# Scores, masks and transposes on 64-row halves of TensorE

## The chip, the cores and the metric

One Trainium2 chip, all 8 cores, in two dies of four. Every core runs the same program on its own share of the work and none talks to another. The time is the device time of the slowest core in microseconds. The kernel before took a median of 196.61 us in 3 runs (196.27 to 197.05).

## The reference

One transformer layer with the norms behind its two blocks, on x of 4 sequences x 1024 rows x 128:

```python
q, k, v = (einsum('bse,hde->bhsd', x, W) + b)         # 16 heads of 64, for each of q, k, v
scores = where(causal, -inf, q @ k.T / sqrt(64))
att = softmax(scores) / sqrt(64)
z = (att @ v).reshape(b, s, 16 * 64)                  # heads and rows mixed by the reshape
x = layernorm(x + z @ proj)
# feed-forward: softmax gate over 16 experts, the best 2, silu(x Wg) * (x Wu) @ Wd, and a shared expert
x = layernorm(x + moe(x))
```

All inputs and the output are f32. The reshape of z takes it straight from (heads, rows, 64) to (rows, 1024), so 512 output rows of a sequence depend on 8 of the heads alone. That is how the work is cut: a core has one sequence and 8 heads, and gives 512 output rows.

## The kernel before

A core's 8 heads are 4 pairs (n). A pair's q and k lie transposed in SBUF, 128 partitions of which the first 64 are the first head and the last 64 the second, for 1024 rows. To keep f32 precision with one-pass f32r products, a value is split into a high part and a low remainder; a product is then hi x hi + hi x lo + lo x hi.

The attention goes in **turns**: one turn is one tile of 128 queries (`qt`, 0 to 7) of one head (`h`), 16 turns to a pair, 64 in all; g = 8 n + qt counts tiles. The causal tile `qt` has (qt + 1) x 128 keys. In each turn TensorE does, in a fixed order:

- `scores(g, h)` (L483): products into `ps_s`, which has 2 banks (1024 f32) per head. For tiles 0 to 3 of the first pair these are three products on the head's own 64 rows (L500, by the helper's L444). Everywhere else they use **stacked** copies made by DMAs (L288): `k2` has k hi on 64 partitions above k lo, `q2` has q hi (or q lo) twice, so two products over 128 rows (L506) give all four partial products. Keys past 512 take a second matmul. Then the mask: identity x mask in bf16 over 128 rows, added to the last 128 columns (L510).
- `transposes` (L513) of the probabilities of four turns back (`T_LAG` = 4): 128x128 tiles, up to four of them into a bank of `ps_t` (L524). ScalarE and VectorE empty the two banks alternately into `pt` (`copy_probs`, L678), and TensorE waits for a bank's own engine only (L521).
- `weighted_values` (L528) of two query tiles, in three parts over three turns (turns 4 gm + 8, 9, 10); its matmuls alternate between the two heads, of which the first writes PSUM partitions 0 to 63 and the second 64 to 127 (L542).
- what `M_AT` plans for that turn in the shared bank `ps_m`: v for each 128 rows (pair 0, turns 0 to 6), the next pair's q and k (L468, four groups of products of 512 columns), the output product (L549), the transpose of x1 (L558), the gate's logits.

The other engines follow in their own queues, strictly in order. VectorE in a turn: take v, the maximum of the turn's scores (L817), its share of the copies (L693), the reciprocal of the turn before (L822), then the low half of q or k (L801) and the first norm's steps. ScalarE: its copy (L691), the exponential (L715), which also sums, the high half of q or k (L706), z out of PSUM (L728). GpSimd multiplies the probabilities by the reciprocals (L339). `scores(g, h)` waits until the exponential of two turns back has freed the head's `ps_s`.

SP issues all large DMAs in one queue: the inputs (L277 to L286), then `stack` for pairs 0 and 1, later the moves of z and `stack` for pairs 2 and 3. The constants (identity, mask) are made by GpSimd in the first 3 us.

Of the kernel before, what the change touches and what calls it, by code (L numbers as in the profile page):

```python
# [16 lines left out]
F32 = mybir.dt.float32  # L17
F32R = mybir.dt.float32r
# [7 lines left out]
P = 128  # L26
# [23 lines left out]
DIRECT = QT // 2  # L50
# [21 lines left out]
T_USES = [(g, h, k0, min(k0 + 4, g % QT + 1)) for g in range(STEPS) for h in range(2) for k0 in range(0, g % QT + 1, 4)]  # L72
T_OF = {}
for _u, (_g, _h, _k0, _k1) in enumerate(T_USES):
    T_OF.setdefault((_g, _h), []).append(_u)
# [43 lines left out]
def layer(nc, d, out):  # L119
    with ExitStack() as ctx:  # L120
# [34 lines left out]
        qk = sb("qk", [P, 2, 2, S], F32R)  # L155
        qk_hi, qk_lo = qk[:, 0], qk[:, 1]
        q2 = [sb(f"q2{i}", [P, 2, 2, S], F32R) for i in range(2)]
        k2 = [sb(f"k2{i}", [P, 2, S], F32R) for i in range(2)]
# [9 lines left out]
        identb = sb("identb", [P, P], BF16)  # L168
        maskb = sb("maskb", [P, P], BF16)
# [55 lines left out]
        stacked = [sem("stacked_first"), sem("stacked_second")]  # L225
# [18 lines left out]
        def score_cols(g, h):  # L244
            return ps_s[:, h, 0:(g % QT + 1) * P]
# [10 lines left out]

        def stacked_by(n, chunk):

            return 16 * (8 * (n + 1) - (4 if chunk == 0 else 0))
# [13 lines left out]
        with nc.Block() as block:  # L273
            @block.sync
            def _(sp):
# [12 lines left out]
                def stack(n, chunk):  # L288

                    sp.wait_ge(m_freed, M_OF["qk", n, 2 * chunk + 1] + 1)  # L290
                    cols = slice(chunk * BANK, (chunk + 1) * BANK)
                    for h in range(2):
                        own = slice(h * DH, (h + 1) * DH)
                        for half in range(2):
                            to = slice(half * DH, (half + 1) * DH)
                            if n > 0 or chunk > 0:
                                sp.dma_start(q2[n % 2][to, h, :, cols].bitcast(F32), qk[own, :, 0, cols].bitcast(F32)
                                             ).then_inc(stacked[chunk], 16)
                            sp.dma_start(k2[n % 2][to, h, cols].bitcast(F32), qk[own, half, 1, cols].bitcast(F32)
                                         ).then_inc(stacked[chunk], 16)  # L300

                stack(0, 0)
                stack(0, 1)

# [6 lines left out]
                stack(1, 0)  # L311
                stack(1, 1)
                for n in range(NPAIR):
# [10 lines left out]
                    if n + 2 < NPAIR:  # L324
                        stack(n + 2, 0)
                        stack(n + 2, 1)
# [6 lines left out]
            def _(pool):  # L333
# [8 lines left out]
                def constants():  # L342
                    nc.gpsimd.memset(ident[:, :], 0.0)
                    nc.gpsimd.memset(maskb[:, :], 0.0).then_inc(blank, 1)
# [4 lines left out]
                    nc.gpsimd.affine_select(out=maskb[:, :], in_=maskb[:, :], compare_op=ALU.is_ge, fill=MASKED,  # L349
                                            base=0, pattern=[[-1, P]], channel_multiplier=1).then_inc(blank, 1)  # L350
                    pool.wait_ge(blank, 2)
                    nc.gpsimd.tensor_copy(identb[:, :], ident[:, :]).then_inc(consts, 1)
# [87 lines left out]
            def _(pe):  # L440
# [42 lines left out]
                def scores(g, h):  # L483
                    n, qt = divmod(g, QT)
                    w = (qt + 1) * P
                    rows = slice(h * DH, (h + 1) * DH)
                    tile = slice(qt * P, (qt + 1) * P)

                    at_least(pe, exp_done, 2 * g + h - 1)
                    if g == 0:  # L490

                        pe.wait_ge(m_freed, M_OF["qk", 0, 1] + 1)
                    elif n > 0 and qt == 0:
                        pe.wait_ge(stacked[0], stacked_by(n, 0))
                    elif qt == DIRECT:
                        if n == 0:
                            pe.wait_ge(stacked[0], stacked_by(n, 0))
                        pe.wait_ge(stacked[1], stacked_by(n, 1))
                    if g < DIRECT:
                        three_products(score_cols(g, h), [x[rows, 0, tile] for x in (qk_hi, qk_lo)],  # L500
                                       [x[rows, 1, 0:w] for x in (qk_hi, qk_lo)], open_end=True)
                    else:
                        for i in range(2):
                            for c0 in range(0, w, BANK):
                                c1 = min(c0 + BANK, w)
                                nc.tensor.matmul(score_cols(g, h)[:, c0:c1], q2[n % 2][:, h, i, tile],  # L506
                                                 k2[n % 2][:, h, c0:c1], start=i == 0, stop=i == 1 and c1 < w)
                    if g == 0 and h == 0:
                        pe.wait_ge(consts, 1)
                    nc.tensor.matmul(score_cols(g, h)[:, w - P:w], identb[:, :], maskb[:, :], start=False,  # L510
                                     stop=True).then_inc(scores_done, 1)

                def transposes(g, h):  # L513

                    pe.wait_ge(probs_done, 2 * g + h + 1)
                    for u in T_OF[g, h]:
                        if u < 2:

                            pe.wait_ge(m_freed, M_OF["qk", 0, 3] + 1)
# [545 lines left out]
```

## Time and profile before

| | us |
|---|---|
| median of 3 runs | 196.61 |
| the profiled execution | 197.04 |
| its span, slowest core (192.9 to 195.5 over the cores) | 195.5 |
| TensorE busy (matmuls) | 179.8 |
| TensorE busy with weight loads | 130.5 |
| VectorE busy | 119.6 |
| ScalarE busy | 106.5 |
| GpSimd busy | 81.5 |

"PE" is TensorE's matmuls and "PEld" its weight loads, which can run beside them. A busy engine is one with an instruction in flight, and matmuls are pipelined: the time from one start to the next is shorter than one matmul's duration. In the rows below a number after L is a line of the kernel, "out<-in" the tiles written and read, "x" a count, and what stands behind "<-" at a row's end is who ended the idle time before it. Where a helper issues an operation, the line is the helper's, and the tile tells which it is.

### The profile page before, as it was taken

Reading aid. Unit: us, or ns where it says so; the run is one execution under the profiler, and the core shown is the slowest. Engines: PE = TensorE matmul, PEld = TensorE weight load, DVE = VectorE, ACT = ScalarE, POOL = GpSimd, SP = SyncE. Lnnn points to the kernel's source line nnn. Section 1 sums busy time; section 2 is a strip of 40 time slices with the busy share of each in tenths; the row PEclk is TensorE's granted clock in tenths of the full one; section 3 lists DMA queues with packets and bytes.
Section 4 is the critical chain, followed back from the end, with each engine's and each line's share of the span. In section 5 each row is a group of like instructions: output and inputs, shape, how many; then the busy total and the mean of one; then the engine's idle time right before and its main releaser. Section 6 shows DMA issues by size and latency. Waiting matters only on the chain.

```text
span 195.5 us, 4504 instructions; the slowest of 8 cores (192.9 to 195.5 us)
## 1 busy us (share of the span) xinstructions
PE 179.8 (92%) x1228; PEld 130.5 (67%) x1228; DVE 119.6 (61%) x316; ACT 106.5 (54%) x244; POOL 81.5 (42%) x121
## 2 busy tenths in 40 slices
PE   6299999999999999999999999989998999988780
PEld 2166667767756776775677677657765879988570
DVE  0359877857555766745576685656785335626773
ACT  0534447877556757756576785556576624425300
POOL 6392523544352544513243455987588000000033
PEclk9999999999999999999999999999999999999999
DMA  4978992680862780086179007713000004000010
GB/s 103 280 218 193 222 192 76 126 196 5 184 142 63 168 202 3 0 160 167 48 167 218 4 0 147 179 33 78 5 0 0 3 0 107 5 0 0 0 30 27
DMA packets 18583, 18.32 MB, mean 94 GB/s; under 512 B 9984, under 2 KB 11904, under 8 KB 18560
## 3 DMA queue, kind: packets, MB, share of 16 engines
q1 hardware_dynamic: 18272, 17.77, 39.1%
q10 hardware_dynamic: 288, 0.27, 0.7%
q8 instruction: 11, 0.18, 0.4%
q14 instruction: 12, 0.10, 0.3%
HBM read 4.14 MB, written 0.26 MB: 23 GB/s over the span
## 4 chain that ended last, share of the span: by engine, by line
PE 82%; issue 5%; DVE 5%; DMA 2%; ACT 2%; POOL 2%; POOLq 0%; SPq 0%; DVEq 0%; ACTq 0%
PE ps_s L506 20%; PE ps_z L542 19%; PE ps_t L524 16%; PE ps_s L444 8%; PE ps_m L444 6%; PE ps_m L554 4%; PE ps_s L510 3%; DMA raw<-xT 2%; PE ps_z L444 1%; POOL rstd L414 1%; PE ps_s L460 1%; PE ps_t L628 1%; PE ps_t L460 1%; DVE probs L915 1%; ACT bv L746 1%
## 5 line engine op out<-in xcount | busy, mean ns | idle before, releaser
L339 POOL TENSOR_SCALAR probs<-probs,rinv 128x128 f32<-128x128 f32 (+7 forms) x64 | 47.7, 746 | 66.6 <-DVE rinv L822 66.6
L817 DVE TENSOR_REDUCE negmax<-ps_s 128x1 f32<-128x128 f32 (+7 forms) x64 | 48.4, 755 | 33.1 <-PE ps_s L510 32.8
L715 ACT ACTIVATE probs<-ps_s,negmax 128x128 f32<-128x128 f32 (+7 forms) x64 | 47.6, 744 | 24.2 <-DVE negmax L817 23.5
L506 PE MATMUL ps_s<-k,q 128*128 128x512 f32 (+3 forms) x176 | 45.4, 368 | 0.9 <-ACT probs L715 0.7
L524 PE MATMUL ps_t<-ident,probs 128*128 128x128 f32 x288 | 42.8, 275 | 0.8 <-ACT pt L691 0.5
L542 PE MATMUL ps_z<-pt,v 128*64 128x256 f32 (+1 forms) x320 | 40.2, 371 | 0.6 <-DVE pt L693 0.4
L506 PEld LDWEIGHTS ps_s<-k,q 128*128 128x128 f32 x176 | 28.5, 189 | 14.2 <-issue 11.4
L691 ACT COPY pt<-ps_t 128x512 f32<-128x512 f32 (+3 forms) x48 | 25.6, 533 | 22.7 <-PE ps_t L524 22.5
L524 PEld LDWEIGHTS ps_t<-ident,probs 128*128 128x128 f32 x288 | 30.9, 141 | 2.0 <-issue 1.5
L693 DVE COPY pt<-ps_t 128x128 f32<-128x128 f32 (+3 forms) x48 | 23.3, 485 | 8.4 <-PE ps_t L524 8.3
L542 PEld LDWEIGHTS ps_z<-pt,v 128*64 128x64 f32 x320 | 19.9, 136 | 12.4 <-issue 6.8
L411 POOL TENSOR_TENSOR veps<-mv,epst 128x1 f32<-128x1 f32 x8 | 1.5, 190 | 37.2 <-DVE mv L834 19.2
L444 PE MATMUL ps_s<-xn,split 128*128 128x256 f32 x108 | 15.3, 288 | 0.6 <-DVE probs L915 0.6
L444 PE MATMUL ps_m<-split 128*128 128x512 f32 x48 | 15.1, 423 | 0.0
L510 PE MATMUL ps_s<-maskb,identb 128*128 128x128 bf16 x64 | 14.7, 230 | 0.0
L444 PEld LDWEIGHTS ps_s<-xn,split 128*128 128x128 f32 x108 | 13.6, 188 | 1.2 <-issue 1.1
L510 PEld LDWEIGHTS ps_s<-maskb,identb 128*128 128x128 bf16 x64 | 6.1, 96 | 10.6 <-issue 9.1
L715 ACT ACTIVATION_READ_ACCUMULATOR probs<-ps_s,negmax 128x1 f32 x64 | 12.5, 195 | 0.0
L822 DVE RECIPROCAL rinv<-rowsum 128x1 f32<-128x1 f32 x64 | 9.8, 153 | 0.0
L444 PEld LDWEIGHTS ps_m<-split 128*128 128x128 f32 x48 | 7.8, 190 | 1.8 <-issue 1.2
L728 ACT COPY zt<-ps_z 128x256 f32<-128x256 f32 x16 | 5.9, 366 | 4.2 <-PE ps_z L542 3.8
L554 PE MATMUL ps_m<-pw,zs 128*128 128x128 f32 x64 | 7.9, 276 | 0.0
(120 smaller groups left out, 183.3 us busy)
## 6 DMA issues: line engine op xcount, KB each, us to landing
q<-qk SPq DMA_DIRECT2D x28, 256.0 KB, 4.1
k<-qk SPq DMA_DIRECT2D x32, 128.0 KB, 3.8
zs<-zt SPq DMA_DIRECT2D x16, 128.0 KB, 2.4
raw<-w_gate_up SPq DMA_DIRECT2D x2, 512.0 KB, 6.0
pw<-proj SPq DMA_DIRECT2D x1, 512.0 KB, 8.5
wd<-w_down SPq DMA_DIRECT2D x1, 512.0 KB, 8.1
raw<-w_qk SPq DMA_DIRECT2D x1, 384.0 KB, 6.6
raw<-xT ACTq DMA_DIRECT2D x1, 256.0 KB, 4.4
```

Source lines behind the costliest of these rows:

```text
L339: nc.gpsimd.tensor_scalar(row, row, rinv[:, h, g % RING:g % RING + 1], SCALE, ALU.mult, ALU.mult).then_inc(probs_done, 1)
L444: last = nc.tensor.matmul(bank, a[x], b[y], start=i == 0, stop=i == 2 and not open_end)
L506: nc.tensor.matmul(score_cols(g, h)[:, c0:c1], q2[n % 2][:, h, i, tile], k2[n % 2][:, h, c0:c1], start=i == 0, stop=i == 1 and c1 < w)
L510: nc.tensor.matmul(score_cols(g, h)[:, w - P:w], identb[:, :], maskb[:, :], start=False, stop=True).then_inc(scores_done, 1)
L524: last = nc.tensor.transpose(ps_t[:, u % 2, (kt - k0) * P:(kt - k0 + 1) * P], probs[:, h, g % RING, kt * P:(kt + 1) * P], ident[:, :])
L542: last = nc.tensor.matmul(ps_z[h * DH:(h + 1) * DH, i0 * P:2 * P], v[:, kt, cols], pt[:, h, gm % 2, kt, i0:2, :].rearrange("p i q -> p (i ...
L554: last = nc.tensor.matmul(ps_m[:, 0:E], zs[:, q].rearrange("p h r -> p (h r)"), pw[:, q, :], start=q == 0, stop=q == HP - 1)
L691: nc.scalar.copy(dst, src).then_inc(evac_act, 1)
L693: nc.vector.tensor_copy(dst, src).then_inc(evac_dve, 1)
L715: nc.scalar.activation(probs[:, h, g % RING, 0:w], score_cols(g, h), ACT.Exp, bias=negmax[:, h, g % RING:g % RING + 1], accum_out=rowsum[: ...
L817: nc.vector.tensor_reduce(negmax[:, h, g % RING:g % RING + 1], score_cols(g, h), AX.X, ALU.max, negate=True).then_inc(max_done, 1)
L822: nc.vector.reciprocal(rinv[:, h, g % RING:g % RING + 1], rowsum[:, h, g % RING:g % RING + 1]).then_inc(rinv_done, 1)
```

## The change

- Scores never use stacked copies. They are three products over 64 rows each, and the two row halves of TensorE get alternate matmuls.
  - Tiles 0 to 3 (`scores_of_pair`): both heads are computed in the even turn, head 0 on rows 0 to 63 into its bank g % 2, head 1 on rows 64 to 127 into its own bank g % 2. The odd turn has no scores.
  - Tiles 4 to 7 (`scores_of_head`): one head per turn. The first half of its keys is done on its rows 0 to 63 into one bank, the second half on rows 64 to 127 into the other bank. For that `kq` holds k and q with the two heads' halves swapped, made by DMAs (`swap_heads`): k for all rows, q only for rows 512 to 1023. The first wait for it is at tile 4 of a pair.
- The mask is two 64-row bf16 matmuls, one with rows in place and one with a swapped copy (`hide`) that two DMAs make behind the input DMAs and before the first `swap_heads`.
- A transpose of 128x128 becomes two of 64 rows: the first 64 queries into bank 0 of `ps_t`, the other 64 into bank 1. A group is now all tiles of both heads (tiles 0 to 3, in the odd turn) or of one head (tiles 4 to 7). ScalarE always empties bank 0, VectorE bank 1, and the next group waits for both copies of the group before.
- At the first turn of pairs 1 to 3 the transposes come before the scores, and those scores wait for all exponentials of the pair before.
- `qk` is double: pair n writes half n % 2.
- The maximum and the exponential read a score tile in two segments for tiles 4 to 7.

```diff
-T_USES = [(g, h, k0, min(k0 + 4, g % QT + 1)) for g in range(STEPS) for h in range(2) for k0 in range(0, g % QT + 1, 4)]
+for _g in range(STEPS):
+    for _h in range(2):
+        if _g % QT >= HALF or _h == 1:
+            T_USES.append((_g, [_h] if _g % QT >= HALF else [0, 1]))
...
+                def swap_heads(n, chunk):
+                    if n > 1:
+                        sp.wait_ge(scores_done, 2 * QT * (n - 1))
+                    sp.wait_ge(m_freed, M_OF["qk", n, 2 * chunk + 1] + 1)
+                    cols = slice(chunk * BANK, (chunk + 1) * BANK)
+                    kinds = slice(1 - chunk, 2)
+                    for h in range(2):
+                        own, other = slice(h * DH, (h + 1) * DH), slice((1 - h) * DH, (2 - h) * DH)
+                        sp.dma_start(kq[other, n % 2, :, kinds, cols].bitcast(F32),
+                                     qk[own, n % 2, :, kinds, cols].bitcast(F32)).then_inc(swapped, 16)
+                sp.wait_ge(consts, 1)
+                for half in range(2):
+                    own, other = slice(half * DH, (half + 1) * DH), slice((1 - half) * DH, (2 - half) * DH)
+                    sp.dma_start(hide[other, 1], hide[own, 0]).then_inc(hide_swapped, 16)
...
+                def scores_of_pair(g):
+                    at_least(pe, exp_done, 2 * g if qt == 0 else 2 * g - 2)
+                    pe.wait_ge(m_freed, M_OF["qk", n, 1] + 1)
+                    for i, (x, y) in enumerate(((hi, hi), (hi, lo), (lo, hi))):
+                        for h in range(2):
+                            nc.tensor.matmul(score_tile(g, h), x[rows[h], 0, qt * P:(qt + 1) * P],
+                                             y[rows[h], 1, 0:w], start=i == 0, stop=False)
+                    if g == 0:
+                        pe.wait_ge(hide_swapped, 32)
+                    for version in range(2):
+                        for h in range(2):
+                            hide_future(score_tile(g, h)[:, w - P:w], h, version)
+                def scores_of_head(g, h):
+                    pe.wait_ge(exp_done, 2 * g + h - 1)
+                    if qt == HALF:
+                        pe.wait_ge(m_freed, M_OF["qk", n, 3] + 1)
+                        pe.wait_ge(swapped, 64 * (n + 1))
+                    for i, (x, y) in enumerate(((0, 0), (0, 1), (1, 0))):
+                        for s in range(2):
+                            nc.tensor.matmul(ps_s[:, h, s * BANK:s * BANK + half],
+                                             source[s][rows[s], x, 0, qt * P:(qt + 1) * P],
+                                             source[s][rows[s], y, 1, s * half:(s + 1) * half],
+                                             start=i == 0, stop=i == 2 and s == 0)
+                    for version in range(2):
+                        hide_future(ps_s[:, h, BANK + half - P:BANK + half], 1, version)
...
+                    at_least(pe, evac_act, u)
+                    at_least(pe, evac_dve, u)
+                    for head in T_USES[u][1]:
+                        for kt in range(g % QT + 1):
+                            for half in range(2):
+                                rows = slice(half * DH, (half + 1) * DH)
+                                last = nc.tensor.transpose(ps_t[:, half, at:at + DH],
+                                                           probs[rows, head, g % RING, kt * P:(kt + 1) * P],
+                                                           ident[rows, rows])
...
                 for turn in range(LAST_TURN):
+                    late = turn > 0 and turn % (2 * QT) == 0
+                    if turn < TURNS and not late:
+                        scores(turn)
                     if turn >= T_LAG:
                         transposes(*divmod(turn - T_LAG, 2))
+                    if turn < TURNS and late:
+                        scores(turn)
```

## Rows read from the trace of the kernel before

**Rows 1.** The page: busy time by engine, and the granted clock in 40 slices.

```profile
PE 179.8 (92%) x1228; PEld 130.5 (67%) x1228; DVE 119.6 (61%) x316; ACT 106.5 (54%) x244; POOL 81.5 (42%) x121
...
PEclk9999999999999999999999999999999999999999
```

**Rows 2.** The page: the chain that ended last, share of the span by line.

```profile
PE ps_s L506 20%; PE ps_z L542 19%; PE ps_t L524 16%; PE ps_s L444 8%; PE ps_m L444 6%; PE ps_m L554 4%; PE ps_s L510 3%; DMA raw<-xT 2%; PE ps_z L444 1%; POOL rstd L414 1%; PE ps_s L460 1%; PE ps_t L628 1%; PE ps_t L460 1%; DVE probs L915 1%; ACT bv L746 1%
```

**Rows 3.** TensorE's waits: us in total, times, longest; the longest of the attention.

```profile
PE ps_s L506 <- ACT probs L715: 0.7, 1, 0.7
```

**Rows 4.** Timeline of TensorE, pair 2: start, duration, operation; turn 0, turn 14, next turn 0.

```profile
79.58 0.33 PE L506 MATMUL ps_s<-k,q 128*128 128x128 f32 x2
...
109.17 1.09 PE L506 MATMUL ps_s<-k,q 128*128 128x512 f32 x4
110.10 0.23 PE L510 MATMUL ps_s<-maskb,identb 128*128 128x128 bf16 x1
110.17 0.83 PE L524 MATMUL ps_t<-ident,probs 128*128 128x128 f32 x6
110.92 0.87 PE L542 MATMUL ps_z<-pt,v 128*64 128x256 f32 x8
...
114.19 0.33 PE L506 MATMUL ps_s<-k,q 128*128 128x128 f32 x2
```

**Rows 5.** Matmuls by line and shape: count, busy us and mean ns, idle before.

```profile
L524 PE MATMUL ps_t<-ident,probs 128*128 128x128 f32 x288 | 42.8, 275 | 0.8 <-ACT pt L691 0.5
L542 PE MATMUL ps_z<-pt,v 128*64 128x256 f32 x256 | 35.8, 393 | 0.6 <-DVE pt L693 0.4
L506 PE MATMUL ps_s<-k,q 128*128 128x512 f32 x92 | 33.7, 432 | 0.9 <-ACT probs L715 0.7
...
L506 PE MATMUL ps_s<-k,q 128*128 128x128 f32 x28 | 5.9, 244 | 0.0
```

**Rows 6.** Weight loads by line and shape, the same columns.

```profile
L524 PEld LDWEIGHTS ps_t<-ident,probs 128*128 128x128 f32 x288 | 30.9, 141 | 2.0 <-issue 1.5
L506 PEld LDWEIGHTS ps_s<-k,q 128*128 128x128 f32 x176 | 28.5, 189 | 14.2 <-issue 11.4
L542 PEld LDWEIGHTS ps_z<-pt,v 128*64 128x64 f32 x320 | 19.9, 136 | 12.4 <-issue 6.8
...
L444 PEld LDWEIGHTS ps_s<-qk 64*128 64x128 f32 x24 | 3.6, 189 | 3.3 <-issue 3.2
```

**Rows 7.** Timeline of TensorE, pair 0: a v product, a 64-row score tile, its mask.

```profile
23.36 0.86 PE L444 MATMUL ps_z<-split 128*128 128x512 f32 x3
24.16 0.96 PE L444 MATMUL ps_s<-qk 64*128 64x512 f32 x3
25.05 0.23 PE L510 MATMUL ps_s<-maskb,identb 128*128 128x128 bf16 x1
```

**Rows 8.** Timeline of VectorE, turns 14 and 15 of pair 2.

```profile
111.91 0.15 DVE L822 RECIPROCAL rinv<-rowsum 128x1 f32<-128x1 f32 x1
111.98 0.73 DVE L801 SCALAR_TENSOR_TENSOR qk<-ps_m,bqs,qk 128x512 fp32r<-128x512 f32 x1
112.63 0.73 DVE L838 TENSOR_SCALAR x<-x1pre,mv,rstd 128x128 f32<-128x128 f32 x1
113.27 1.21 DVE L817 TENSOR_REDUCE negmax<-ps_s 128x1 f32<-128x1024 f32 x1
```

**Rows 9.** VectorE and ScalarE by line and shape, columns as in rows 5.

```profile
L693 DVE COPY pt<-ps_t 128x384 f32<-128x384 f32 x12 | 6.7, 555 | 4.2 <-PE ps_t L524 4.2
L817 DVE TENSOR_REDUCE negmax<-ps_s 128x1 f32<-128x512 f32 x8 | 5.5, 692 | 9.4 <-PE ps_s L510 9.4
...
L715 ACT ACTIVATE probs<-ps_s,negmax 128x1024 f32<-128x1024 f32 x8 | 8.9, 1115 | 2.7 <-DVE negmax L817 2.7
```

**Rows 10.** SP's queue at the start, its last input DMA, and that DMA's time to landing.

```profile
6.83 0.67 SPq L286 DMA_DIRECT2D wd<-ws_down  x1
...
DMA to landing us min/median/max: 9.8/9.8/9.8
```

More of the change, by code:

```diff
@@ L49 @@
 RING = 3
-DIRECT = QT // 2
+HALF = QT // 2
 T_LAG = 4
@@ L151, in layer @@
         wd = sb("wd", [P, NT, E])
[L155 to L158, printed above, removed]
+        qk = sb("qk", [P, 2, 2, 2, S], F32R)
+        kq = sb("kq", [P, 2, 2, 2, S], F32R)
         v = sb("v", [P, QT, HCOLS])
@@ L481, in values, with hide_future @@
                                    [wv[:, i, :] for i in range(2)]).then_inc(m_filled, 1)
-                def scores(g, h):
+                def hide_future(tile, half, version):
+                    rows = slice(half * DH, (half + 1) * DH)
+                    last = nc.tensor.matmul(tile, hide[rows, version, 0, :], hide[rows, version, 1, :], start=False,
+                                            stop=version == 1)
+                    if version == 1:
+                        last.then_inc(scores_done, 1)
@@ L499, in scores @@
[L499 to L511, printed above, removed]
+                    hi, lo = qk[:, n % 2, 0], qk[:, n % 2, 1]
+                    rows = [slice(0, DH), slice(DH, P)]
+                    at_least(pe, exp_done, 2 * g if qt == 0 else 2 * g - 2)
+                    pe.wait_ge(m_freed, M_OF["qk", n, 1] + 1)
@@ new lines, in scores_of_head @@
+                def scores_of_head(g, h):
+                    n, qt = divmod(g, QT)
+                    half = (qt + 1) * DH
+                    rows = [slice(0, DH), slice(DH, P)]
+                    own, other = qk[:, n % 2], kq[:, n % 2]
+                    source = [own, other] if h == 0 else [other, own]
+                    pe.wait_ge(exp_done, 2 * g + h - 1)
[10 more added lines that the diff above has]
+                        hide_future(ps_s[:, h, BANK + half - P:BANK + half], 1, version)
@@ L513, in transposes, with scores @@
+                def scores(turn):
+                    g, h = divmod(turn, 2)
+                    if g % QT >= HALF:
+                        scores_of_head(g, h)
+                    elif h == 0:
+                        scores_of_pair(g)
                 def transposes(g, h):
                     pe.wait_ge(probs_done, 2 * g + h + 1)
-                    for u in T_OF[g, h]:
-                        if u < 2:
-                            pe.wait_ge(m_freed, M_OF["qk", 0, 3] + 1)
-                        at_least(pe, evac_act if u % 2 == 0 else evac_dve, u // 2)
-                        _, _, k0, k1 = T_USES[u]
-                        for kt in range(k0, k1):
-                            last = nc.tensor.transpose(ps_t[:, u % 2, (kt - k0) * P:(kt - k0 + 1) * P],
-                                                       probs[:, h, g % RING, kt * P:(kt + 1) * P], ident[:, :])
-                        last.then_inc(t_done, 1)
+                    if (g, h) not in T_AT:
+                        return
+                    u = T_AT[g, h]
+                    if u == 0:
+                        pe.wait_ge(m_freed, M_OF["qk", 0, 3] + 1)
+                    at_least(pe, evac_act, u)
+                    at_least(pe, evac_dve, u)
+                    at = 0
+                    for head in T_USES[u][1]:
+                        for kt in range(g % QT + 1):
+                            for half in range(2):
+                                rows = slice(half * DH, (half + 1) * DH)
+                                last = nc.tensor.transpose(ps_t[:, half, at:at + DH],
+                                                           probs[rows, head, g % RING, kt * P:(kt + 1) * P],
+                                                           ident[rows, rows])
+                            at += DH
+                    last.then_inc(t_done, 1)
```

112 lines of the change are left out of this document (49 added, 63 removed).

## The prediction

> **What bounds the kernel now.** I read the page first: TensorE is busy for 179.8 of 195.5 us, at 9 tenths in nearly every slice, with the granted clock at 2.4 GHz's full share throughout [rows 1]. Then the chain that ended last: its largest entries are TensorE's scores, weighted values and transposes, one behind the other [rows 2]. Then TensorE's waits: in the attention its longest is 0.7 us, for an exponential, once [rows 3]. So the time of the attention is the sum of what TensorE issues. I name a turn by its place 0 to 15 in a pair of heads. Turn 0 of one pair starts at 79.58 us and of the next at 114.19, so a steady pair lasts 34.6 us [rows 4]. Whether the gain arrives then hangs on what the other engines do inside that.
>
> **Prices per instruction.** Six transposes take 0.83 us and one takes 0.275, so they follow each other every (0.83 - 0.275)/5 = 0.111 us [rows 4, 5]. An f32 product of 256 columns takes 0.393 us and the transpose, with its 128 columns of identity, 0.275, so 128 columns stream in about 0.118: a transpose is bound by its stream [rows 5]. For the f32r products of the scores, (432 - 244)/384 = 0.49 ns a column, 0.23 us for 512, 0.12 for 256; 128 columns are bound by their weight load, see next. Weight loads: 189 ns for 128 f32r columns, 136 for 64 columns, so 53 ns for 64 columns and 107 for 128; the load of a transpose, 141, answers to 58 ns. The load of a 64-row operand takes 189 as well: half the rows is not half the load [rows 6].
>
> Do two halves of the array run at once? No row shows it for rows, but one shows it for columns: the weighted values alternate between two 64-column halves, and eight of them with streams of 0.24 us take 0.87 us [rows 4]; one after the other they'd need 1.9. I take it that row halves do the same, each with its own bank, because they are issued in the same alternating way. Ends: no overlap at all, or full overlap.
>
> **Scores.** Before, per head: 2 passes of all keys (the eight widths give 0.23, 0.23, 0.35, 0.46, 0.68, 0.70, 0.82, 0.93 us, the long ones with a second matmul for the keys past 512) and a mask of 0.066 each (110.17 - 110.10 in the row of turn 14): 4.93 us, 9.87 for both heads. (The row of 1024 keys agrees: 110.10 - 109.17 = 0.93 [rows 4].) After, tiles 0 to 3: 3 passes over both heads at once, 3 x (0.11 + 0.12 + 0.18 + 0.23) = 1.91 us, and 0.12 to 0.13 for two rounds of masks each, 2.43 in all. Tiles 4 to 7: 3 passes over half the keys, 3 x (0.147 + 0.176 + 0.205 + 0.232) = 2.28 per head, and 0.12 each for two masks on one half, 5.52 for both heads. Sum 7.95: a gain of 1.9 us a pair. Ends: a gain of 1.9, or with no overlap 3 passes for 2, a loss of 4.6.
>
> **Transposes.** 72 tiles a pair become 144 half-height ones with 64 columns each: a stream of 0.057 us beside a load of 0.058, in two halves at once. I take 0.06 per tile where there was 0.111: 72 x 0.051 = 3.7 us a pair. Ends: 0.057, or 0.23 if two loads and two streams all queue (a loss of 8.6). With loads that queue and streams that overlap it is 2 x 0.058 = 0.116, no gain.
>
> **Switches.** In pair 0 the scores already run on 64 rows between products on 128 rows: 24.16 - 23.36 = 0.80 us for three products of 0.23, and 25.05 - 24.16 = 0.89 for three more, so going in and coming back costs 0.10 + 0.19: about 0.1 of drain each way, and 0.1 for the first f32r load, which nothing covers (the mask's own load behind the second switch is a short bf16 one) [rows 7]. The change makes all scores and transposes 64-row. The weighted values were another shape before too; but projections, the output product, x1's transpose and the gate's logits were not, and now each stands between two switches: four blocks a pair in turns without values (3, 7, 11, 15) pay both, 0.4 with an f32r load each way, and two that stand behind values (turns 1 and 13) pay one more, 0.35 together: +2.0 us. Ends: 1.0 (drain only) and 2.4.
> The Trainium skill (TensorEngine Tiling (Array Packing), Key Properties) says that changing the tiling mode drains TensorE; the trace agrees with its 0.1 us.
>
> So TensorE's own sum for a steady pair is 34.6 - 1.9 - 3.7 + 2.0 = 31.0 us.
>
> **What becomes late next.** Other edits take buffers away. (a) A transpose group now fills both PSUM banks of ps_t, and the next group waits for both copies of the one before, where each engine used to have its own bank. VectorE's copy stands in its queue behind the maximum of the same turn. (b) The first scores of a pair wait for the last exponential of the pair before. Both meet at the pair's end. With the end of turn 14's scores as 0, VectorE does the maximum 1.22, copy 0.56, reciprocal 0.15, low half of q 0.73, x1 0.73 (starts follow 0.05 to 0.1 closer than that) [rows 8, 9], so the maximum of turn 15 runs from 3.3 to 4.5 and the copy behind it to 5.0. TensorE has done transposes, values, turn 15's scores, transposes and projection by 3.7 and stands until 5.1 for (a); then it transposes to 5.5 and stands until the exponential (1.12, and some 0.2 for its sum) is done at 5.9 to 6.0 for (b). Stall: 1.9 us. The maximum of turn 15 was already queued behind x1 before [rows 8], but nothing waited for it so soon. Ends: 0 (if VectorE gets ahead) to 3 us. Elsewhere the cover holds: in turn 14 the copy ends 1.9 us after the scores, and the next group starts after 0.36 + 0.65 + 0.35 + 0.94 = 2.3. Half a us of idle that the 34.6 holds I let go against small stalls in turns 8 to 10, where the scores shrink to 0.56 us but wait for the exponential two turns back. Steady pair: 31.0 + 1.9 = 32.9, a gain of 1.7. The wait for the stacked copies at turn 0 goes; it was hidden. The swapped copies are half the bytes and are first needed at turn 8, over 10 us later: nothing.
>
> **The start.** The first mask now waits for two small DMAs that swap it. SP issues them behind ws_down, so at 7.5 and 8.0 us, in a queue where ws_down, issued at 6.83, landed 9.8 us later, at 16.6 [rows 10]. I put their landing at 17; ends 15 and 18. TensorE gets to the mask at 14.7: it stands 2.2 us, with the values behind it. VectorE had the q and k low halves until 16.2 anyway, but then starts its chain later, and in turns 0 to 7 it is the bound: maxima from 0.28 to 0.69, 3.9 in all, eight banks of values at the price of a maximum of 512, 5.5, reciprocals 1.2, copies 0.7, so 11.3 us [rows 8, 9], begun 1 to 2 us later than it was and with nothing left to catch up: turn 8 comes 1.0 us late. In turns 8 to 15 VectorE's work is 14.9 us against 16.9 that they took; less the stall at the pair's end, 0.6 is gained. Pair 0: +0.4 us.
>
> **The last pair** has three such blocks instead of five (+1.2), no boundary behind it, and stalls in turns 7 to 10 where there was already one of 0.7: -1.9 - 3.7 + 1.2 + 1.2 = -3.2. The 30 transposes behind the last turn are waited for by the softmax's chain: nothing. The FFN is untouched.
>
> **Sum.** 0.4 - 1.7 - 1.7 - 3.2 = -6.2 us. The profiled execution took 197.04 us, 1.5 more than its span; 197.0 - 6.2 = 190.8. The median of the runs shown, 196.61, lies 0.4 lower: 190.4. I say 190.5, with 187 to 194 for this case.
>
> **Rivals.**
> A, the sum arrives whole: VectorE and ScalarE (119.6 and 106.5 us busy, 61% and 54%) find their slack, as they might. Then 34.6 falls to 31 in two pairs, 4 in the last, 1 in the first: 196.6 - 12, near 185. For it: the shares [rows 1]. Against: the order at the pair's end.
> B, the single buffer binds everywhere: each group of transposes waits for a copy behind a maximum, and the turns go by VectorE's queue. A stall of 0.4 us more in each of 12 late turns with little cover gives back 5: 195.5, about level. Against: 2.3 us of cover against 1.9 in turn 14.
> C, the other side: weight loads of the two halves do not overlap. Each load keeps its full length on 64 rows [rows 6], and there are twice as many. Transposes gain nothing (+3.7 against my sum); a pass of scores costs at least 2 x 0.107 (2.62 for 2.28 per head late, 2.68 for 1.91 early, +1.45). A pair is 31.0 + 3.7 + 1.45 = 36.1, with a shorter stall 36.5, so +1.9 four times: 204. It decides as soon as the loads overlap by less than about half. For it: the load's length; against: the paired values, whose loads and streams together fit 0.87 us (but their loads would fit even in a queue).
> D, neither loads nor streams overlap: scores +6.5 and transposes +12 a pair against my sum; 250. That is the change not doing what it says.
> The Trainium skill (TensorE: Matmul & The Clock Gate, LDWEIGHTS (loading the stationary operand)) says that a load's time goes by its columns, not its rows; the trace agrees, 189 ns for both heights. Its Part 3 of the same page says that loads overlap running products if their row groups differ, which no row here shows; by that C falls.
>
> **Chances.** Forecast 0.50, A 0.22, B 0.11, C 0.14, D 0.03. 0.5% is 1 us, about what a measurement of this kernel can tell from nothing. Faster by more: 0.50 + 0.22 + 0.05 of B = 0.77; within: 0.06 (B); slower: 0.17. The range 183 to 199 takes in all but C and D.
>
> **What would show it.** Two score matmuls of two halves starting within some 10 ns; transpose groups of 6 tiles in about 0.5 us where there were 0.83; gaps of 0.1 to 0.2 us before and behind projections; TensorE waiting for VectorE's pt copy and for probs at turn 0 of pairs 1, 2 and 3; the first mask released at about 17 us by a DMA. I am wrong if the loads of the two halves are spaced by their length, or if the pair's end shows no stall.

## The result and the profile after

The changed kernel takes 201.12 us (median of 4, 199.57 to 201.69) against 196.44 for the kernel before: ratio 1.022, 95% interval 1.0153 to 1.0286. By the medians it is slower by 4.7 us, by the ratio 4.3; the forecast was 6 us faster. The profiled execution took 201.69 us with a span of 200.1. Below, a median is over all executions of a run and a ratio over the undisturbed ones alone; where a run has no ratio, too few of these were left.

The page of the changed kernel: busy time, granted clock in 40 slices of 5 us, and the chain by engine (before: TensorE 82% of the chain by engine, the clock full [rows 1]).

```profile
PE 169.2 (85%) x1668; PEld 120.5 (60%) x1668; DVE 119.9 (60%) x316; ACT 101.8 (51%) x244; POOL 81.6 (41%) x121
...
PEclk9975699999999999979999985999999999999999
...
PE 54%; DVE 14%; issue 13%; ACT 6%; DMA 5%; SPq 4%; POOL 2%; DVEq 1%; POOLq 0%; ACTq 0%
```

TensorE is busy for 10.6 us less, and the span is 4.6 longer. It stands more, and three times the clock is down: at 10 to 25 us, near 85 and near 120. TensorE's waits of the changed kernel (us in total, times, longest):

```profile
PE ps_s L494 <- DMA hide<-hide: 7.6, 1, 7.6
PE ps_t L560 <- DVE pt L735: 6.6, 9, 1.3
PE ps_s L530 <- ACT probs L758: 1.7, 6, 0.5
PE ps_s L509 <- ACT probs L758: 1.0, 3, 0.3
```

**The start.** SP's queue, TensorE at the first mask, and the swapping DMAs' time to landing:

```profile
7.46 0.74 SPq L291 DMA_DIRECT2D wd<-ws_down  x1
8.31 2.05 SPq L308 DMA_DIRECT2D hide<-hide  x2
...
11.06 0.55 PE L509 MATMUL ps_s<-qk 64*128 64x128 f32 x6 [0.84 <-DVE qk L844]
19.19 0.40 PE L494 MATMUL ps_s<-hide 64*128 64x128 bf16 x4 [7.58 <-DMA hide<-hide]
...
DMA to landing us min/median/max: 7.5/8.7/10.0
```

The second one, issued at 9.03, landed 10.0 us later, as ws_down did before [rows 10], so at 19.0 and not at 17. And TensorE was at the mask at 11.6 us on this core, not at 14.7: 7.6 us of standing. The eight cores stood 4.5 to 7.6 us (on each, TensorE's wait for `hide`). The clock behind it, by stretches of the slowest core (us, busy of each engine with counts, granted clock, DMA share, GB/s):

```profile
12.90:23.10 10.20, 3.91 (x16) 2.70 (x16) 1.80 (x5) 0.92 (x4) 2.67 (x3) 0.50 0.86 200
84.50:88.00 3.50, 3.50 (x30) 1.83 (x24) 2.15 (x7) 1.35 (x5) 1.48 (x2) 0.51 0.26 56
```

The columns are TensorE, its weight loads, VectorE, ScalarE and GpSimd. 0.50 is the lower level of the clock, 1.2 GHz, for ten microseconds. A v product of three matmuls, 0.86 us before [rows 7], takes 1.65 at 19.51 us.

**The end of a pair.** Timeline of TensorE, end of pair 1 and start of pair 2 (the same place in the kernel before: [rows 4, 8]), and VectorE beside it. The last row of the first block is the same place at the end of pair 0:

```profile
78.68 0.50 PE L530 MATMUL ps_s<-kq 64*128 64x512 f32 x1
78.68 0.50 PE L530 MATMUL ps_s<-qk 64*128 64x512 f32 x1
...
79.60 0.55 PE L560 MATMUL ps_t<-ident,probs 64*128 64x64 f32 x11
80.23 0.94 PE L452 MATMUL ps_m<-split 128*128 128x512 f32 x3
82.47 0.65 PE L560 MATMUL ps_t<-ident,probs 64*128 64x64 f32 x14 [1.30 <-DVE pt L735]
83.47 0.55 PE L509 MATMUL ps_s<-qk 64*128 64x128 f32 x6 [0.35 <-ACT probs L758]
83.83 0.32 PE L494 MATMUL ps_s<-hide 64*128 64x128 bf16 x4
84.08 1.55 PE L580 MATMUL ps_z<-pt,v 128*64 128x256 f32 x8
...
48.88 0.65 PE L560 MATMUL ps_t<-ident,probs 64*128 64x64 f32 x14 [0.68 <-DVE pt L735]
```

```profile
80.00 0.73 DVE L882 TENSOR_SCALAR x<-x1pre,mv,rstd 128x128 f32<-128x128 f32 x1
80.65 1.21 DVE L860 TENSOR_REDUCE negmax<-ps_s 128x1 f32<-128x1024 f32 x1
81.79 0.54 DVE L735 COPY pt<-ps_t 128x384 f32<-128x384 f32 x1
```

The two halves of turn 15's scores start in the same hundredth of a us. TensorE stands 1.30 us for the copy behind the maximum and 0.35 for the exponential, the stall that the forecast placed here (1.4 and 0.5). What it did not place comes next: eight weighted values take 1.55 us at 84.08, where the same eight take 1.08 on a core of experiment 1 whose clock stays up. The clock has gone to 1.2 GHz for 3.4 us, though TensorE has work in all of them. At the end of pair 0, where the stand is 0.68 us and not 1.30, no core's clock falls; at the ends of pairs 1 and 2 it falls on five of the eight.

### The profile page after: what moved, and what is told of

It reads as the page before. It is cut to its first block, busy times and chain, and to the rows that moved or that the text cites. A ratio compares the mean times of both kernels' runs of the same rounds, so it can differ in the third digit from the quotient of the medians.

```text
span 200.1 us, 5346 instructions; the slowest of 8 cores (196.1 to 200.1 us)
## 1 busy us (share of the span) xinstructions
PE 169.2 (85%) x1668; PEld 120.5 (60%) x1668; DVE 119.9 (60%) x316; ACT 101.8 (51%) x244; POOL 81.6 (41%) x121
## 4 chain that ended last, share of the span: by engine, by line
PE 54%; DVE 14%; issue 13%; ACT 6%; DMA 5%; SPq 4%; POOL 2%; DVEq 1%; POOLq 0%; ACTq 0%
PE ps_z L580 14%; PE ps_s L530 7%; PE ps_t L560 7%; PE ps_s L509 6%; DVE negmax L860 6%; PE ps_s L452 5%; DMA hide<-hide 5%; PE ps_m L452 5%; PE ps_m L592 4%; ACT probs L758 3%; DVE pt L735 2%; PE ps_z L452 2%; PE ps_s L494 2%; POOL rstd L422 1%; DVE qk L844 1%
## 5 line engine op out<-in xcount | busy, mean ns | idle before, releaser
L580 PE MATMUL ps_z<-pt,v 128*64 128x256 f32 (+1 forms) x320 | 43.1, 392 | 0.2 <-DVE pt L735 0.2
L560 PE MATMUL ps_t<-ident,probs 64*128 64x64 f32 x576 | 30.2, 230 | 6.7 <-DVE pt L735 6.6
L560 PEld LDWEIGHTS ps_t<-ident,probs 64*128 64x128 f32 x576 | 26.3, 142 | 15.0 <-issue 13.6
L733 ACT COPY pt<-ps_t 128x384 f32<-128x384 f32 (+5 forms) x48 | 23.1, 481 | 15.1 <-PE ps_t L560 14.9
L735 DVE COPY pt<-ps_t 128x384 f32<-128x384 f32 (+5 forms) x48 | 26.4, 550 | 6.4 <-PE ps_t L560 6.1
L530 PE MATMUL ps_s<-qk 64*128 64x320 f32 (+3 forms) x96 | 26.4, 381 | 1.0 <-ACT probs L758 1.0
L530 PE MATMUL ps_s<-kq 64*128 64x320 f32 (+3 forms) x96 | 26.4, 381 | 0.8 <-ACT probs L758 0.7
L494 PE MATMUL ps_s<-hide 64*128 64x128 bf16 x128 | 14.0, 226 | 7.6 <-DMA hide<-hide 7.6
L530 PEld LDWEIGHTS ps_s<-qk 64*128 64x128 f32 x96 | 14.9, 184 | 6.2 <-issue 5.6
L530 PEld LDWEIGHTS ps_s<-kq 64*128 64x128 f32 x96 | 14.9, 184 | 4.6 <-issue 4.3
L509 PE MATMUL ps_s<-qk 64*128 64x128 f32 (+3 forms) x96 | 12.6, 370 | 1.9 <-ACT probs L758 1.0
L509 PEld LDWEIGHTS ps_s<-qk 64*128 64x128 f32 x96 | 8.1, 208 | 6.8 <-issue 6.5
```

Of the source, the lines that this page charges most:

```text
L494: last = nc.tensor.matmul(tile, hide[rows, version, 0, :], hide[rows, version, 1, :], start=False, stop=version == 1)
L509: nc.tensor.matmul(score_tile(g, h), x[rows[h], 0, qt * P:(qt + 1) * P], y[rows[h], 1, 0:w], start=i == 0, stop=False)
L530: nc.tensor.matmul(ps_s[:, h, s * BANK:s * BANK + half], source[s][rows[s], x, 0, qt * P:(qt + 1) * P], source[s][rows[s], y, 1, s * half: ...
L560: last = nc.tensor.transpose(ps_t[:, half, at:at + DH], probs[rows, head, g % RING, kt * P:(kt + 1) * P], ident[rows, rows])
L580: last = nc.tensor.matmul(ps_z[h * DH:(h + 1) * DH, i0 * P:2 * P], v[:, kt, cols], pt[:, h, gm % 2, kt, i0:2, :].rearrange("p i q -> p (i ...
L733: nc.scalar.copy(dst, src).then_inc(evac_act, 1)
```

## The experiments

**1. No DMA at the start.** GpSimd makes the swapped identity and mask itself.

```diff
-                sp.wait_ge(consts, 1)
-                for half in range(2):
-                    own, other = slice(half * DH, (half + 1) * DH), slice((1 - half) * DH, (2 - half) * DH)
-                    sp.dma_start(hide[other, 1], hide[own, 0]).then_inc(hide_swapped, 16)
...
+                    nc.gpsimd.memset(hide[:, 1], 0.0).then_inc(blank, 1)
+                    pool.wait_ge(blank, 3)
+                    nc.gpsimd.affine_select(out=hide[:, 1, 0], in_=hide[:, 1, 0], compare_op=ALU.not_equal, fill=1.0,
+                                            base=DH, pattern=[[-1, P]], channel_multiplier=1)
...
+                    nc.gpsimd.affine_select(out=hide[DH:P, 1, 1], in_=hide[DH:P, 1, 1], compare_op=ALU.is_ge,
+                                            fill=MASKED, base=0, pattern=[[-1, P]],
+                                            channel_multiplier=1).then_inc(hide_swapped, 1)
```

> The changed kernel, but GpSimd makes the swapped identity and mask itself in the first 5 us, and no DMA is waited for at the first mask. My theory: the start is most of the loss. The mask waited 7.6 us and TensorE ran at half clock for some 10 us behind that. Without it the first maximum comes where it came before, the clock of the first pair is full, and the time is 192 to 194 us, below the kernel before. Rival: the halves themselves are no gain (switches, one buffer for both copies), the start costs 2 to 3 us alone: 198 to 199 us.

Measured: 195.48 us, ratio 0.991 (0.9881 to 0.9943): 0.9% below the kernel before, between the two expectations. The cores tell why it is no more:

```profile
core 2: 188.1 us, clock 0.998
core 3: 189.3 us, clock 0.998
core 4: 192.5 us, clock 0.964
core 5: 193.0 us, clock 0.970
```

Where the clock stays up through the attention (cores 1, 2, 3 and 6) the span is 188.1 to 189.3 us, about what was forecast (195.5 - 6.2 = 189.3). Part of that is a core's earlier start; from the first maximum to the end these cores take 173.4 to 173.8 us, the cores of the kernel before 179.2 to 179.6, so the change itself brings 5.8. Core 4's clock is down for 6.8 us from 25.1 and 3.4 from 79.7, core 5's for 6.8 from 75.4 and 3.4 from 113.0, and the slowest core is the time.

**2. The wait alone, in the kernel before.** Two DMAs of the same shape in the same place; the first mask waits for them and nothing reads them.

```diff
+                sp.wait_ge(consts, 1)
+                for half in range(2):
+                    sp.dma_start(hide[other, 1], hide[own, 0]).then_inc(hide_swapped, 16)
                 stack(0, 0)
...
-                        pe.wait_ge(consts, 1)
+                        pe.wait_ge(hide_swapped, 32)
```

> The kernel before, with the two small swapping DMAs issued as in the changed one and the first mask waiting for them (nothing reads what they write). My theory: the wait alone, with its clock, costs what the start cost in the changed kernel: 5 to 7 us, so 201.5 to 203.5 us. Rival, that the start is cheap because VectorE is busy until 16 us anyway: under 2.5 us, 197 to 199 us.

Measured: 210.36 us against 197.0, so 13.4 us, twice what I expected at most. Its slowest core by stretches:

```profile
20.00:30.00 10.00, 10.00 (x27) 6.12 (x28) 4.31 (x13) 2.53 (x9) 3.50 (x5) 0.50 0.49 138
30.00:42.50 12.50, 12.50 (x37) 8.19 (x37) 5.38 (x13) 3.29 (x8) 1.87 (x3) 0.50 0.13 38
42.50:59.00 16.50, 16.50 (x111) 11.80 (x110) 12.74 (x26) 12.54 (x25) 6.16 (x7) 1.00 0.45 97
```

TensorE stood 5.2 us, and then its clock stayed at 1.2 GHz until 42.5 us, for 27 us in all, with the engine never idle in the last 25 of them. One core of the same execution is a check: core 5 came to the mask at 16.2 us, when the DMAs had landed, stood for nothing, kept its clock and took 196.9 us (179.4 from its first maximum to the end, as in the kernel before), while the seven that stood 3.3 to 6.3 us took 202.7 to 208.7. So neither the two DMAs nor the mask's new place in the tile `hide` costs the time. A wait can cost more behind it than in it.

**3. The stand at the start filled.** 24 matmuls on zeros ahead of the wait, in the changed kernel.

```diff
+                        for i in range(24):
+                            nc.tensor.matmul(ps_z[:, :], zeros[:, 0:P], zeros[:, :], start=True, stop=True)
                         pe.wait_ge(hide_swapped, 32)
```

> The changed kernel with 24 matmuls on zeros between the first scores and their mask, into a bank that is not in use, so that TensorE works while it waits. The wait stays, the clock should not fall behind it. If the half clock of the first pair costs 1.5 to 3 us by itself, this run is that much faster than the changed kernel, 198 to 199.5 us. If the clock costs nothing because VectorE bounds those turns, it stays at 201 us.

Measured: 201.57 us, ratio 1.019 (1.0152 to 1.0232), no faster than the changed kernel's 1.022. The clock was cured at the start: on seven cores turn 8's maximum came 12.1 to 12.3 us behind turn 0's, in the changed kernel 13.4 to 14.8. But the clocks of seven cores fell at the end of pair 1 or 2, for 3.4 to 10.2 us in sum, and the gain was gone. So this run neither confirms nor refutes a price for the start's clock; it needs the other place cured too.

**4. Transposes of full height**, with the groups and both waits of the changed kernel, on the base of experiment 1.

```diff
-                            for half in range(2):
-                                rows = slice(half * DH, (half + 1) * DH)
-                                last = nc.tensor.transpose(ps_t[:, half, at:at + DH],
-                                                           probs[rows, head, g % RING, kt * P:(kt + 1) * P],
-                                                           ident[rows, rows])
+                            bank, at = (head, kt) if both else (kt % 2, kt // 2)
+                            last = nc.tensor.transpose(ps_t[:, bank, at * P:(at + 1) * P],
+                                                       probs[:, head, g % RING, kt * P:(kt + 1) * P], ident[:, :])
```

> As the run that makes the swapped copy with GpSimd, but transposes are 128x128 again, in the same groups and with the same wait for both copies; scores and masks stay on halves. What the half-height transposes bring by themselves: by my sum 3.7 us a pair less some switches that come on top here (scores to transposes and back), so this run is 8 to 14 us slower than the one with half-height transposes, 200 to 207 us. Rival: the turns are bound by VectorE and the waits for copies, and it is under 4 us slower.

Measured: 200.21 us, ratio 1.018 (1.0121 to 1.0239). All eight cores keep their clock through the attention here, and their spans are 196.3 to 198.5 us, against 188.1 to 189.3 on the four such cores of experiment 1: the half-height transposes bring some 8 us, at the low end of what I expected of this run. Pairs 1 and 2 take 35.5 and 35.9 us here and 33.6 and 33.9 there, so they bring 2 us a steady pair, and not the 3.7 of the forecast. The slowest cores differ less, 4.7 us, because this one's clock doesn't fall at the pairs' end (it stands 0.77 us there, not 1.30).

**5. The stand at the pairs' end filled.** Base 1, with five matmuls on zeros ahead of the first transposes of pairs 1 to 3.

```diff
+                    if late:
+                        pe.wait_ge(z_done, turn // 4 - 2)
+                        for i in range(5):
+                            nc.tensor.matmul(ps_z[:, :], zeros[:, 0:P], zeros[:, :], start=True, stop=True)
                     if turn >= T_LAG:
```

> The run that makes the swapped copy with GpSimd (195.5 us, on its cores without a fall of the clock 188 to 189 us of span), with five matmuls on zeros into a free bank ahead of the transposes of the first turn of pairs 1 to 3, where TensorE stands for 1.3 us. Theory: the clock falls because of that stand, so with it filled the slow cores come down to the others: about 191 to 192 us. Rival: the falls come from what runs in turns 0 to 2 (sparse 64-row work), not from the stand; then the time stays at 195 us or grows by the filling.

Measured: 191.15 us, ratio 0.970 (0.9659 to 0.9742). No core's clock falls at a pair's end any more (one still falls at 25 us, see experiment 12). TensorE does more work and the kernel is 4.3 us faster than base 1: that is the least that those falls cost. Only the stand was filled, the turns behind it are the same: the stand brings the fall.

**6. VectorE copies ahead of the maximum in turn 15**, base 1.

```diff
+                    copy_first = turn % (2 * QT) == 2 * QT - 1
+                    if turn >= T_LAG and copy_first:
+                        copy_probs(dve, False, *divmod(turn - T_LAG, 2))
                     if turn < TURNS:
                         maxima(*divmod(turn, 2))
-                    if turn >= T_LAG:
+                    if turn >= T_LAG and not copy_first:
                         copy_probs(dve, False, *divmod(turn - T_LAG, 2))
```

> The same base, but in turn 15 of a pair VectorE copies the transposed probabilities before it does the maximum of that turn. Theory: the 1.3 us for which TensorE waits for that copy shrink to under 0.3, but the exponential of turn 15 comes 0.5 us later and the first scores of the pair wait for it, so a pair is 0 to 0.5 us shorter; less of a stand in one piece and so fewer falls of the clock: 193 to 195 us. Rival: the stand only moves behind the transposes and the time stays at 195.5 us.

Measured: 199.2 us, worse than its base. The waits of its core 7 show the theory's half that holds and the one that doesn't:

```profile
PE ps_s L518 <- ACT probs L767: 5.8, 3, 1.9
PE ps_t L569 <- DVE pt L744: 2.9, 8, 0.7
```

The wait for the copy is shorter and the one for the last exponential is 1.9 us in one piece, three times. Seven cores' clocks fell at an end of a pair, three of them at two or more, and five of the seven at the end of pair 0, where none fell with the stand of 0.68 us.

**7. The first tile of a pair by head**, ahead of the transposes as in the kernel before: head 0 in turn 0, which needs only the exponential of turn 14, head 1 in turn 1; `scores_alone` does the three products and both masks on the head's own rows. Base 1.

```diff
+                    if g > 0 and g % QT == 0:
+                        scores_alone(g, h)
...
-                    late = turn > 0 and turn % (2 * QT) == 0
+                    late = False
```

> The same base, but the first tile of pairs 1 to 3 is computed for one head in each of the first two turns, ahead of the transposes, as in the kernel before; head 0 waits for the exponential of turn 14 only. Theory: VectorE and ScalarE get work 2 us earlier at the boundary, TensorE's wait for the last exponential (0.35 us) goes, and a pair is 0.5 to 1 us shorter, 192 to 194 us. Rival: the copy behind the maximum still holds the transposes, TensorE waits as long, and the two heads no longer overlap (0.45 us more a pair): 195 to 197 us.

Measured: 189.73 us, ratio 0.962 (0.9568 to 0.967), better than expected. Its boundary:

```profile
71.73 0.93 PE L461 MATMUL ps_m<-split 128*128 128x512 f32 x3
72.59 0.55 PE L535 MATMUL ps_s<-qk 64*128 64x128 f32 x3
72.98 0.28 PE L503 MATMUL ps_s<-hide 64*128 64x128 bf16 x2
73.97 0.65 PE L584 MATMUL ps_t<-ident,probs 64*128 64x64 f32 x14 [0.70 <-DVE pt L759]
74.55 1.08 PE L604 MATMUL ps_z<-pt,v 128*64 128x256 f32 x8
```

The wait for the exponential is gone, the copy is waited for 0.70 instead of 1.30 us, and the eight values take 1.08 us, those of the full clock. No core's clock falls at a pair's end. A pair takes 32.8 us (41.0 to 73.8) where base 1 takes 33.6.

**8. The edits of 6 and 7 together**, both diffs as above, base 1.

> Both edits at the boundary at once on the same base: copy before the maximum in turn 15, and the first tile by head. Theory: neither wait is left at the boundary, no stand is long enough for the clock to fall, and the slowest core is like the undisturbed ones less 1 to 1.5 us a pair: 187 to 190 us. Rival: falls of the clock come from elsewhere, 193 us or more.

Measured: 191.71 us, ratio 0.971 (0.966 to 0.9758): 2 us worse than 7 alone, so the copy stays behind the maximum. The rival, that falls of the clock come from elsewhere, doesn't explain it: no clock fell at a pair's end. The first scores now wait for ScalarE (1.6 us in 3 waits) and later turns come later.

**9. The swapping DMAs third in SP's queue**, in the changed kernel.

```diff
                 sp.dma_start(wv_raw[:, :], d["w_v"]).then_inc(wv_in, 16)
+                sp.wait_ge(consts, 1)
+                for half in range(2):
+                    own, other = slice(half * DH, (half + 1) * DH), slice((1 - half) * DH, (2 - half) * DH)
+                    sp.dma_start(hide[other, 1], hide[own, 0]).then_inc(hide_swapped, 16)
                 sp.dma_start(bv[:, :], d["b_v"]).then_inc(bv_in, 16)
```

> The changed kernel with its two small swapping DMAs issued third in SP's queue, right behind the values' weights, and not behind all the inputs. Theory: what made them land at 18 to 19 us is the queue of 1.7 MB of other inputs ahead of them; issued at 2.9 us they land by 9 us, the first mask waits for nothing and the run comes to that with GpSimd's copy, 194 to 197 us. Rival: small descriptors are slow wherever they stand, and delay the x and weights behind them; 199 us or more.

Measured: 196.17 us, ratio 0.986 (0.9793 to 0.9924), that of experiment 1 within the intervals. Issued at 2.95 us they took 4.7 to 5.5 us and nothing waits for them. It was the place in the queue that made them late.

**10. Both stands filled, all waits kept**, in the changed kernel: the diffs of experiments 3 and 5.

> The changed kernel with matmuls on zeros in both places where TensorE stands: 24 at the first mask, 5 at the first turn of pairs 1 to 3. All waits stay. Theory: the clock stays up behind both, and what is left is the bare wait at the start, 4 to 5 us over the run with only the pairs' boundary filled and no wait at the start (191.2): 195 to 197 us. So the start costs 4 to 5 in waiting, and the clock the other 4 to 6 of the changed kernel's 201. Rival: the falls of the clock move elsewhere and it stays at 199 to 201 us.

Measured: 198.9 us, ratio 1.007 (1.0041 to 1.0098). The clock holds, but the start costs more than my 4 to 5 us: 1.007 against 0.970 of experiment 5 is 7.3 us. The first maximum comes about 5 us later (19.2 to 20.2 against 13.2 to 15.5), that much is the wait with its filling. Another 1.0 us goes in turns 0 to 7: turn 8's maximum comes 12.2 us behind turn 0's on most cores, in experiment 5 11.2. For the rest I have a place and no cause: the output products wait up to 3.2 us for z's moves here (two waits on core 7), in experiment 5 up to 0.9.

**11. The kernel before with the start wait, filled**: experiment 2 with the 24 matmuls of experiment 3 ahead of its wait.

> The kernel before with the start wait (210.4 us), and 24 matmuls on zeros while it waits. Theory: of the 13.4 us that the wait cost there, 3 to 4 are waiting and 9 to 10 the half clock for 10 to 27 us behind it; filled, 199 to 202 us. Rival: the filling doesn't keep the clock up, because the work behind it in turns 0 to 3 is sparse: 205 us or more.

Measured: 203.92 us, ratio 1.026 (1.0207 to 1.0322), between theory and rival. By the medians, 6.4 of the 13.4 us of experiment 2 were the clock and 6.9 the wait; by this run's ratio the wait is 5.2. Either way the wait's share is too large and the clock's too small, as the zeros cost something too: on six cores they last longer than the DMAs, and the first mask comes at 18.1 to 20.5 us where the standing cores of experiment 2 had it at 17.1 to 19.7.

**12. Experiment 7 with late inputs behind the swaps of pair 0.**

```diff
-                sp.dma_start(pw[:, :, :], d["proj"]).then_inc(pw_in, 16)
-                sp.dma_start(x_tok[:, :, :], d["x_tok"].rearrange("(n p) e -> p n e", p=P)).then_inc(late_in, 16)
...
                 swap_heads(0, 1)
+                sp.dma_start(pw[:, :, :], d["proj"]).then_inc(pw_in, 16)
+                sp.dma_start(x_tok[:, :, :], d["x_tok"].rearrange("(n p) e -> p n e", p=P)).then_inc(late_in, 16)
...
```

> The best so far (GpSimd's swapped copy, first tile by head, 189.7 us) with the inputs that are needed late (output weights, x rows, gate and down weights) issued behind the swaps of pair 0. Theory: the swapped k and q of pair 0, for which turn 8 waited 0.8 to 2.3 us on some cores, land earlier, those cores gain that much: 188.5 to 189.5 us. Rival: the wait was of little weight because VectorE bounds those turns; 189.7 us, unchanged.

Measured: 189.32 us, ratio 0.960 (0.9546 to 0.9647). It can't be told from 7: the rival. The traces show what moved all the same. With the start free, turn 8 waits for the swapped q and k on some cores, and this is a third stand at which a clock can fall: in experiment 7 five cores wait 0.7 to 1.7 us and two of their clocks fall at 25 us, in experiment 9 four wait 1.3 to 2.7 and all four fall, in experiment 5 one waits 2.3 and its clock is down for 10.2 us. Here no core waits and none falls. Either of the two is 4% faster than the kernel before and 6% faster than the changed one.

## Why the prediction was wrong

- **Halves overlap: right.** Rivals C and D are out. Loads of two halves and matmuls of two halves start together, and half-height transposes follow each other every (0.65 - 0.22)/13 = 0.033 us (0.22 is the median of one), so 0.066 a tile where I had 0.06:

```profile
L560 PE MATMUL ps_t<-ident,probs 64*128 64x64 f32 x576 | 30.2, 230 | 6.7 <-DVE pt L735 6.6
L560 PEld LDWEIGHTS ps_t<-ident,probs 64*128 64x128 f32 x576 | 26.3, 142 | 15.0 <-issue 13.6
```

  A load of 64 rows takes 142 ns, as one of 128 does (141 [rows 6]); two run beside each other. Rival C's 204 us lies nearest to the result, by chance: what it names did not happen. Rival B is out as well: within pairs 1 and 2, before the pair's end, TensorE's longest wait for VectorE or ScalarE is 0.31 us. The Trainium skill (TensorE: Matmul & The Clock Gate, Part 3: Packing small matmuls) says that matmuls in different row groups run concurrently, and that a load overlaps matmuls of another row group. The trace agrees: the score products of the two halves, and their loads, most often start 3 to 4 ns apart.
- **The sum for the attention: near in all, not pair by pair. The wait at the pair's end: right** in place and nearly in size (1.65 us for 1.9). Both hold where the clock holds. Core 2 of experiment 1 against core 2 of the kernel before, starts of the maxima in us:

| | turn 0 | pair 1 | pair 2 | pair 3 | last maximum | end |
|---|---|---|---|---|---|---|
| before | 16.0 | 45.4 | 80.0 | 114.6 | 146.8 | 195.2 |
| experiment 1 | 14.7 | 43.1 | 76.7 | 110.6 | 139.1 | 188.1 |

  Pairs 1 and 2 gain 1.0 and 0.7 (forecast 1.7 each), pair 3 gains 3.7 (3.2), pair 0 gains 1.0 with the start free, and the rest loses 0.6: 5.8 in sum. That this comes so near to 6.2 is in part luck, as pair 0 made up for pairs 1 and 2. Rival A, 31 us a pair, is out: it took 33.6.
- **The start: wrong, and the first step that failed.** The step said "I put their landing at 17", "it stands 2.2 us" and, since VectorE bounds turns 0 to 7, "Pair 0: +0.4 us". It measured 19.0 on the slowest core and a stand of 4.5 to 7.6 us. Over the kernel before, the first maximum came 4.2 us later (19.2 against 15.0, means of the cores) and turn 8's 5.2 later (33.1 against 27.9): all of it was kept, with the clock's part on top. Two errors made it: the landing of the DMA before it was taken for its own though it is issued 1.5 to 2.2 us later behind the same queue, and the time at which TensorE gets there was read off one core, the latest of the eight in the kernel before (14.8 us, the others from 12.3), when it was 11.6 on the slowest of the changed kernel. That a busy VectorE hides a stand of TensorE failed too: on that core VectorE was done with the low halves at 12.3 us and stood 7.4 us until the mask.
- **The clock: not in the sum at all, the second step that failed.** The prediction read a full clock off [rows 1] and carried it over, though it forecast the stands that brought it down. By experiments 5 and 10 against 1 and the changed kernel, it costs at least 4.3 us at the pairs' ends with the start free, and 3 us (1.022 to 1.007) at the start and the pairs' ends together in the changed kernel as it is; the zeros that keep it up are in these figures.
- **The swapped q and k: "nothing" held** in the changed kernel, where no core waits for them, but only because its start is so late (experiment 12).

So it is 191 us with both out, 195.5 with the clock's falls, 201 with the start too. The forecast named the stall at the pair's end and the DMA at the start, and priced both by their length alone.

## What to carry to other kernels

A wait on TensorE is to be priced with the clock behind it: when a change makes TensorE's work shorter, list the stands that it opens (here 1.3 us at the end of a pair), and look whether the slow cores' clocks fall there. A few matmuls on zeros in the stand show in one run what the clock costs; giving the engine real work there (the next tile's scores by head) is better still: 189.7 us against 191.2. A small DMA that the first work waits for belongs ahead of the large inputs in its queue, or is made on an engine.

## What I had not expected of the hardware

- After a stand of 5.2 us the clock stayed at 1.2 GHz for up to 27 us with TensorE busy throughout by the records but for the first 2, in turns that mix v products and single-half 64-row scores (experiment 2).
- A stand of 1.30 and one of 0.35 us a microsecond apart brought some cores down to 1.2 GHz and left others up, in the same execution. A stand of 1.31 us alone, behind the last pair, did it on no core of experiments 1 and 7. Why one core's clock falls and another's, with the same stands, does not stays open. The core with the fall sets the time, so the effect in the median is larger than its mean over cores.
- Five matmuls on zeros, 1.0 us, prevent it (191.2 against 195.5 us).
- Why z's moves are waited for in some runs (up to 3.2 us in experiments 3 and 10, 2.5 in the changed kernel, none in the kernel before) stays open.
